# A key stage with four out banks, three squares on ScalarE, later transposes and a merged ratio operation

## The diff under test

Four things in the key stage. The out products of a chunk go to four PSUM banks (4 to 7) in place of two used twice, and the receptance products use the banks in the other order. Squares of key groups 0, 2 and 7 are done on ScalarE, from the relu's output, with semaphores of their own; the other five stay on VectorE. The transposes of chunk i+1 stand one key group later. The numerator and denominator of a unit are one VectorE operation on 2 x 512 elements in place of two on 512. With that goes a new order of the units, squares, mixes and evacuations in VectorE's, ScalarE's, GpSimd's and the load queue's lists: a pass ends its own four units, where before the last was ended in the next pass.

```diff
--- before.py
+++ after.py
@@ -154,7 +154,8 @@
     C_y, C_x, C_so = sems("C_y", 2), sems("C_x", 3), sems("C_so", 3)
     C_wo, C_x1, C_st, C_pl, C_ap = (sem("C_" + n) for n in ("wo", "x1", "st", "pl", "ap"))
     C_tp, C_ev, C_cy, C_dn, C_mx = (sem("C_" + n) for n in ("tp", "ev", "cy", "dn", "mx"))
-    C_mk, C_re, C_sq, C_fo = sem("C_mk"), sem("C_re"), sem("C_sq"), sems("C_fo", 4)
+    C_mk, C_re, C_fo = sem("C_mk"), sem("C_re"), sems("C_fo", 4)
+    C_sv, C_sa = sem("C_sv"), sem("C_sa")
     C_mr, C_sg, C_ro = sem("C_mr"), sem("C_sg"), sems("C_ro", 2)
 
 
@@ -246,7 +247,7 @@
         e.wait_ge(W_ld[u % 2], 16 * (u // 2 + 1))
         e.wait_ge(W_in, u + 1)
         if u >= 1:
-            e.wait_ge(W_nd, 3 * u)
+            e.wait_ge(W_nd, 2 * u)
             e.wait_ge(W_cp, u)
         for a in range(2):
             e.tensor_tensor_scan(AB[:, a, 0:513], dw[:, b:b + 1].to_broadcast([128, 513]),
@@ -255,17 +256,15 @@
     def w_ratio(e, u):
         w, b = wt2[u % 2], u % DC
         e.wait_ge(W_sc, 2 * u + 2)
-        e.scalar_tensor_tensor(w[:, 1, 8:520], w[:, 1, 8:520], eu[:, b:b + 1], AB[:, 1, 0:512],
-                               ALU.mult, ALU.add).then_inc(W_nd, 1)
-        e.scalar_tensor_tensor(w[:, 0, 8:520], w[:, 0, 8:520], eu[:, b:b + 1], AB[:, 0, 0:512],
-                               ALU.mult, ALU.add).then_inc(W_nd, 1)
-        e.wait_ge(W_nd, 3 * u + 2)
+        e.scalar_tensor_tensor(w[:, 0:2, 8:520], w[:, 0:2, 8:520], eu[:, b:b + 1],
+                               AB[:, 0:2, 0:512], ALU.mult, ALU.add).then_inc(W_nd, 1)
+        e.wait_ge(W_nd, 2 * u + 1)
         e.scalar_tensor_tensor(w[:, 2, 8:520], w[:, 2, 8:520], 1.0, w[:, 0, 8:520], ALU.add,
                                ALU.mult).then_inc(W_nd, 1)
 
     def w_recip(e, u):
         w = wt2[u % 2]
-        e.wait_ge(W_nd, 3 * u + 3)
+        e.wait_ge(W_nd, 2 * u + 2)
         e.activation(w[:, 2, 8:520], w[:, 2, 8:520], AF.Ln).then_inc(W_ln, 1)
         e.wait_ge(W_ln, 2 * u + 1)
         e.activation(w[:, 2, 8:520], w[:, 2, 8:520], AF.Exp, scale=-1.0).then_inc(W_ln, 1)
@@ -655,6 +654,20 @@
 
 
 
+    ACT_SQ = (0, 2, 7)
+
+    def wait_square(e, n):
+
+        i, g = n // 8, n % 8
+        before = sum(h < g for h in ACT_SQ)
+        if g in ACT_SQ:
+            e.wait_ge(C_sa, len(ACT_SQ) * i + before + 1)
+        else:
+            e.wait_ge(C_sv, (8 - len(ACT_SQ)) * i + g - before + 1)
+
+    def out_bank(i, q, oh):
+        return bank[6 + oh if i == 0 else 6 - 2 * q + oh]
+
     def c_x_load(e, k):
         if k >= 3:
             e.wait_ge(C_ap, k - 2)
@@ -673,7 +686,7 @@
 
     def c_fk_store(e, i, g):
         n = 8 * i + g
-        e.wait_ge(C_sq, n + 1)
+        wait_square(e, n)
         e.dma_start(fk2_d[i, :, 2 * g:2 * g + 2, :, :].rearrange("p b q x -> p (b q x)"),
                     fst[n % 4]).then_inc(C_fo[n % 4], 16)
 
@@ -681,7 +694,7 @@
         c_y_load(e, 1)
         for i in range(NC):
             v = c_unit(i)
-            if v <= NU:
+            if i == 0:
                 w_store(e, v - 1)
             if v < NU:
                 if i == 0:
@@ -696,7 +709,6 @@
             if v < NU:
                 w_store(e, v)
                 w_load(e, v + 2)
-            if v < NU:
                 w_store(e, v + 1)
                 w_load(e, v + 3)
             if i < NC - 2:
@@ -710,6 +722,7 @@
                 w_store(e, v + 2)
                 if v + 4 < NU:
                     w_load(e, v + 4)
+                w_store(e, v + 3)
 
     def wkv_parts_stored(e):
         for j in range(2):
@@ -729,10 +742,10 @@
             if v < NU:
                 w_init(e, v)
                 w_carry(e, v)
+                w_init(e, v + 1)
             if i < NC - 1:
                 c_factors(e, i + 1)
             if v < NU:
-                w_init(e, v + 1)
                 w_carry(e, v + 1)
                 w_init(e, v + 2)
                 w_carry(e, v + 2)
@@ -777,7 +790,7 @@
                     e.wait_ge(w_fk[g], 16)
                 n = 8 * i + g
                 if n >= 2:
-                    e.wait_ge(C_sq, n - 1)
+                    wait_square(e, n - 2)
                 else:
                     e.wait_ge(A_er, 8 * NA)
                 for j in range(4):
@@ -786,19 +799,20 @@
                                        fwk_sb[g][:, kc, j * 128:j * 128 + 128], mk2[i % 2][:, kc, :],
                                        start=(kc == 0), stop=(kc == DC - 1))
                 ins.then_inc(C_mk, 1)
-                if 2 <= g < 6 and i < NC - 1:
-                    c_transpose(e, i + 1, (g - 2,))
+                if 3 <= g < 7 and i < NC - 1:
+                    c_transpose(e, i + 1, (g - 3,))
             if i == 0:
                 e.wait_ge(w_fr, 16)
             for q in range(2):
                 for oh in range(2):
-                    if i < NC - 1:
-                        if q == 0:
-                            e.wait_ge(C_ev, 8 * (i + 1) + 6 + 2 * oh)
-                        else:
-                            e.wait_ge(C_x1, 4 * (i + 1) + 3 + oh)
+                    if i == NC - 1:
+                        e.wait_ge(C_sg, 4 * (i - 1) + 2 * q + oh + 1)
+                    elif q == 0:
+                        e.wait_ge(C_x1, 4 * (i + 1) + oh + 1)
+                    else:
+                        e.wait_ge(C_ev, 8 * (i + 1) + 6 + 2 * oh)
                     for kc in range(DC):
-                        ins = e.matmul(bank[4 + 2 * q + oh],
+                        ins = e.matmul(bank[6 - 2 * q + oh],
                                        mr2[i % 2][:, kc, q * 128:q * 128 + 128],
                                        fwr_sb[:, kc, oh * 512:oh * 512 + 512], start=(kc == 0),
                                        stop=(kc == DC - 1))
@@ -811,14 +825,16 @@
         e.wait_ge(C_y[i % 2], 16 * (i // 2 + 1))
         for q in range(2):
             for oh in range(2):
-                if q == 1:
-                    e.wait_ge(C_x1, 4 * i + oh + 1)
+                if i >= 2:
+                    e.wait_ge(C_sg, 4 * (i - 2) + 2 * q + oh + 1)
+                elif i == 1 and q == 1:
+                    e.wait_ge(C_ev, 6 + 2 * oh)
                 elif i == 1:
                     e.wait_ge(C_x1, 3 + oh)
-                elif i >= 2:
-                    e.wait_ge(C_sg, 4 * (i - 2) + 3 + oh)
+                elif q == 1:
+                    e.wait_ge(C_x1, oh + 1)
                 for kc in range(DC):
-                    ins = e.matmul(bank[6 + oh], yc2[i % 2][:, kc, q * 128:q * 128 + 128],
+                    ins = e.matmul(out_bank(i, q, oh), yc2[i % 2][:, kc, q * 128:q * 128 + 128],
                                    wo_sb[:, kc, oh * 512:oh * 512 + 512], start=(kc == 0),
                                    stop=(kc == DC - 1))
                 ins.then_inc(C_wo, 1)
@@ -830,10 +846,8 @@
                 e.wait_ge(C_ev, 8 * i + 2 * t - 2)
             elif i == 0:
                 e.wait_ge(A_er, 8 * NA)
-            elif i == 1:
-                e.wait_ge(C_ev, 6 + 2 * t)
             else:
-                e.wait_ge(C_sg, 4 * (i - 2) + t + 1)
+                e.wait_ge(C_x1, 4 * i + 3 + t)
             for d in range(2):
                 dc = 2 * t + d
                 for q in range(2):
@@ -849,7 +863,7 @@
             if oh == 0:
                 e.wait_ge(C_x[k % 3], 16 * (k // 3 + 1))
             e.wait_ge(C_wo, 4 * i + g + 1)
-            e.scalar_tensor_tensor(x1t[k % 3][:, o], bank[6 + oh], 1.0, x1t[k % 3][:, o], ALU.mult,
+            e.scalar_tensor_tensor(x1t[k % 3][:, o], out_bank(i, g // 2, oh), 1.0, x1t[k % 3][:, o], ALU.mult,
                                    ALU.add).then_inc(C_x1, 1)
 
     def c_relu2(e, i, g):
@@ -859,7 +873,7 @@
             e.wait_ge(C_fo[n % 4], 16 * (n // 4))
         b = 2 * (g % 2)
         e.scalar_tensor_tensor(fst[n % 4], ps[:, b:b + 2, :].rearrange("p b x -> p (b x)"), 0.0,
-                               rt2[n % 2], ALU.max, ALU.mult).then_inc(C_sq, 1)
+                               rt2[n % 2], ALU.max, ALU.mult).then_inc(C_sv, 1)
 
     def c_mix(e, i, dc):
         n = 8 * i + dc
@@ -881,27 +895,22 @@
         e.wait_ge(A_mr, 8 * NA)
         for dc in range(DC):
             c_mix(e, 0, dc)
-        w_y(e, NU // 4 - 1)
+        w_y(e, c_unit(0) - 1)
         for i in range(NC):
             v, more, w = c_unit(i), i < NC - 1, c_unit(i) < NU
-            if more:
-                c_x1(e, i + 1, (0, 1))
-            if i >= 1 and v <= NU:
-                w_y(e, v - 1)
             if w:
                 w_scan(e, v)
             if more:
+                c_x1(e, i + 1, (0, 1))
+            if w:
+                w_ratio(e, v)
+            if more:
                 c_x1(e, i + 1, (2, 3))
             if w:
-                w_ratio(e, v)
-            c_relu2(e, i, 0)
-            if w:
                 w_scan(e, v + 1)
+                w_ratio(e, v + 1)
+                w_y(e, v)
             c_relu2(e, i, 1)
-            if w:
-                w_y(e, v)
```

(42 more changed lines are left out.)

## The program it belongs to

```python
out = wkv(w, time_first, k, v)      # recurrence along time, a numerator / a denominator
x = x + out * sr @ w_output         # sr = sigmoid(r)
xn2 = layer_norm(x, ln2_w, ln2_b)
lx2 = time_shift(xn2)
fk = (xn2 * f_time_mix_k + lx2 * (1.0 - f_time_mix_k)) @ f_w_key
fr = (xn2 * f_time_mix_r + lx2 * (1.0 - f_time_mix_r)) @ f_w_recept
vk = jnp.square(jax.nn.relu(fk)) @ f_w_value
x = x + jax.nn.sigmoid(fr) * vk
```

## Baseline

| what | value |
|---|---|
| time, median of 3 runs | 2823.85 us (2820.83 to 3129.38) |
| the profiled execution: time, span of its slowest core | 2805.26 us, 2803.7 us |
| busy over the span: PE, DVE, ACT, POOL | 92%, 49%, 29%, 8% |
| stretch 536 to 680 us: PE, DVE, ACT busy of 144.00 us; granted clock | 127.88, 112.26, 77.11 us; 0.94 |
| stretch 820 to 960 us: PE, DVE, ACT busy of 140.00 us; granted clock | 126.92, 114.44, 75.61 us; 0.95 |
| stretch 1180 to 1320 us: PE, DVE, ACT busy of 140.00 us; granted clock | 138.04, 68.37, 61.30 us; 1.00 |
| L955, the relu on ScalarE, 128x1024 f32, mean | 1019 ns |
| L258 and L260, the two halves of the ratio, 128x512 f32, mean in 840 to 891 us | 748 and 749 ns |

### Its profile

One profiled execution on the slowest core, in us unless ns is written; L12 is line 12 of the kernel. 1 busy time (PEld: TensorE's weight loads), 2 busy tenths in 40 slices (PEclk: granted clock), 3 DMA queues, 4 the chain that ended last, 5 costly groups with the idle time before them and its releaser, 6 DMA issues.

```text
span 2803.7 us, 46875 instructions; the slowest of 8 cores (2779.5 to 2803.7 us)
## 1 busy us (share of the span) xinstructions
PE 2568.6 (92%) x16896; PEld 1674.0 (60%) x16896; DVE 1370.9 (49%) x2048; ACT 826.4 (29%) x1222; POOL 237.0 (8%) x633
## 2 busy tenths in 40 slices
PE   4689996598889898999899999999999999999998
PEld 2244442366666666777344444687777777777775
DVE  4488884588787787643344444322222222222222
ACT  5456552355555555543000000111111111111110
POOL 2011111111101111100000000000000000000000
PEclk9899998799999999999999999999999999999999
DMA  9956658755454454647799987731111111111210
GB/s 187 217 180 218 210 188 190 188 179 176 163 183 174 161 184 170 179 131 179 223 247 257 246 243 227 210 59 46 47 57 42 39 38 38 38 46 39 63 37 31
DMA packets 276598, 401.57 MB, mean 143 GB/s; under 512 B 51088, under 2 KB 153488, under 8 KB 276368
## 3 DMA queue, kind: packets, MB, share of 16 engines
q1 hardware_dynamic: 210384, 253.85, 28.5%
q0 software_dynamic: 25088, 46.14, 10.7%
q10 hardware_dynamic: 40896, 98.58, 9.7%
HBM read 276.87 MB, written 159.38 MB: 156 GB/s over the span
## 4 chain that ended last, share of the span: by engine, by line
PE 63%; DVE 13%; DMA 12%; issue 6%; ACT 3%; POOL 1%; DVEq 1%; ACTq 1%; SPq 0%; POOLq 0%
PE psum L1218 24%; PE psum L1090 13%; PE psum L1232 12%; PE psum L785 8%; DMA arena<-w_d 3%; DMA arena<-fk_d 3%; DMA w_d<-arena 3%; DVE arena L252 3%; PE psum L461 2%; DVE arena L476 2%; PE psum L821 2%; DMA arena<-x 2%; DVE arena L861 1%; PE psum L801 1%; DVE arena L483 1%
## 5 line engine op out<-in xcount | busy, mean ns | idle before, releaser
L1218 PE MATMUL psum<-arena 128*128 128x256 bf16 x6144 | 674.6, 273 | 4.1 <-DVE arena L1121 4.1
L1218 PEld LDWEIGHTS psum<-arena 128*128 128x128 bf16 x6144 | 601.8, 98 | 77.8 <-issue 4.5
L785 PE MATMUL psum<-arena 128*128 128x256 bf16 x4096 | 481.1, 279 | 50.3 <-DVE arena L861 49.5
L785 PEld LDWEIGHTS psum<-arena 128*128 128x128 bf16 x4096 | 406.6, 100 | 117.5 <-issue 59.3
L1090 PE MATMUL psum<-arena 128*128 128x512 bf16 x1920 | 422.2, 383 | 19.7 <-DMA arena<-fk_d 19.7
L461 PE MATMUL psum<-arena 128*128 128x512 bf16 x1536 | 351.9, 386 | 39.1 <-DVE arena L476 16.9
L1250 DVE SCALAR_TENSOR_TENSOR arena<-psum,arena 128x512 bf16<-128x512 f32 x192 | 132.8, 692 | 505.6 <-PE psum L1218 501.4
L1244 ACT ACTIVATE arena<-psum 128x512 bf16<-128x512 f32 x192 | 115.0, 599 | 841.1 <-PE psum L1218 841.1
L1090 PEld LDWEIGHTS psum<-arena 128*128 128x128 bf16 x1920 | 189.1, 99 | 252.8 <-issue 31.7
L1232 PE MATMUL psum<-arena 128*128 128x512 bf16 x1536 | 334.0, 379 | 0.0
L461 PEld LDWEIGHTS psum<-arena 128*128 128x128 bf16 x1536 | 151.4, 99 | 219.1 <-issue 57.1
(11 more groups left out here) (94 smaller groups left out, 1944.3 us busy)
## 6 DMA issues: line engine op xcount, KB each, us to landing
w_d<-arena SPq DMA_DIRECT2D x192, 256.0 KB, 3.0
arena<-w_d SPq DMA_DIRECT2D x64, 768.0 KB, 5.7
arena<-x SPq DMA_DIRECT2D x68, 512.0 KB, 8.3
fk_d<-arena ACTq DMA_DIRECT2D x128, 256.0 KB, 3.1
arena<-fk_d SPq DMA_DIRECT2D x32, 1024.0 KB, 10.0
x_tm<-arena ACTq DMA_DIRECT2D x32, 512.0 KB, 3.8
arena<-x_tm SPq DMA_DIRECT2D x32, 512.0 KB, 11.0
y_tm<-arena ACTq DMA_DIRECT2D x32, 512.0 KB, 7.5
```

The lines of the kernel that those rows point to most:

```text
L785: ins = e.matmul(fkb[2 * (g % 2) + j // 2][:, :, j % 2, :], fwk_sb[g][:, kc, j * 128:j * 128 + 128], mk2[i % 2][:, kc, :], start=(kc == 0) ...
L1218: ins = e.matmul(bank[2 * (n % 2) + w][:, 256 * j:256 * j + 256], (wg_sb, wu_sb)[w][:, kc, hc * 128:hc * 128 + 128], yf[i % 2][:, kc, :], ...
```

## Expected

TensorE was taken to set the key stage's end, with idle waits. Savings of 4 to 5.6 us in 12 passes, some 4 us in the first and 3.7 us behind the units gave 55 to 75 us: 2760 us, range 2732 to 2797.

## On the chip

Change in run time: -1.7%.

The changed kernel takes 2773.55 us (median). Its ratio to the kernel before is 0.9826, 95% interval 0.9800 to 0.9851: 49 us faster by the 2823.85 us of before. Runs in which one die was disturbed are left out of every ratio here.

What follows compares the result with a forecast made beforehand.

Steps and rivals of the forecast that it cites:

- the four-bank out products take away the wait for VectorE to empty a bank: 12 waits of 1.7 us: Key stage, out products: four banks remove TensorE's 12 waits of 1.7 us, and results can wait longer on VectorE.
- The squares: Key stage: three squares moved to ScalarE take 3 x 1.2 = 3.7 us off VectorE; ScalarE has room.
- The merge: Units on VectorE: the merged ratio operation saves under 0.3 us a unit and alone hardly counts.
- the third key group would wait for the first square: Key stage, new order: that square stands behind scan, sums and reciprocal, so the gain isn't complete.
- where the remaining wait of about 2 us still costs clock: Key-stage pass: 47.7 us in this case, 46 us otherwise, by adding up VectorE's order.
- The term that was too large: Key stage: a shorter pass saves 4 to 5.6 us in each of 12 passes.
- The first pass: Key stage's first pass: some 4 us saved, added to the 12 passes' saving.
- the pass behind the units: Key stage, first pass after the units end: 3.7 us saved.
- faster by over 2%: Whole kernel's time: chance 0.58, against 0.38 for within 2% and 0.04 for slower.
- The other side: ScalarE's in-order queue makes three groups a pass wait 3 us more; freed waits given back, time 2850 us; slower 0.04.

## Afterwards

### Why the prediction was right in direction, and wrong in cause and size

**The outcome's main cause is the new order of the units**, taken with the later transposes and the merged ratio operation. It alone, with squares on VectorE and two out banks, brings a pass with units from 51.60 to 48.97 us and the kernel to a ratio of 0.988. On top of it the three squares on ScalarE bring 1.1 us a pass with two banks and 1.8 us with four. In the old order they bring 0.25 us, less than the scatter of the cores (50.4 to 52.4 us). The four banks bring nothing in either order: alone they left the time at 1.000 of the kernel before, and the changed kernel with two banks took 0.984 against 0.983. TensorE's waits in a pass say the same (mean of passes 1 to 11 and of eight cores): 5.7 us in the kernel before, 5.8 us with the four banks alone, 5.7 us with the squares alone, 3.7 us with the order alone, 2.4 us in the changed kernel.

**How the order does it.** In the kernel before a unit's product came late, so the load into its buffer and the scan that needs that load came late, and the square of key group 3 stood behind that scan in VectorE's list. One pass of that kernel, which opens at 841.52 us, VectorE first and then TensorE's waits before the out products, the third and the sixth key group:

```profile
862.66 0.68 DVE L279 SCALAR_TENSOR_TENSOR arena<-arena 128x512 bf16<-128x512 f32 x1
...
869.90 2.35 DVE L252 TENSOR_TENSOR_SCAN arena<-arena 128x513 f32<-128x513 f32 x2 [3.09 <-DMA arena<-w_d]
872.16 1.20 DVE L861 SCALAR_TENSOR_TENSOR arena<-psum,arena 128x1024 bf16<-128x1024 f32 x1
```

```profile
846.25 3.61 PE L821 MATMUL psum<-arena 128*128 128x512 bf16 x16 [1.11 <-DVE arena L852]
...
858.91 5.32 PE L785 MATMUL psum<-arena 128*128 128x256 bf16 x32 [2.06 <-DVE arena L861]
...
873.50 3.65 PE L785 MATMUL psum<-arena 128*128 128x256 bf16 x32 [0.98 <-DVE arena L861]
```

In the mean of passes 1 to 11 of the profiled core the product (L279) starts 21.8 us into the pass and the square (L861) ends at 32.8 us. With the order alone the product starts at 17.9 us and the square ends at 29.9 us; with the squares alone it is 20.6 and 32.5 us, hardly earlier than before. So the wait before the sixth group, 0.8 to 4.3 us a pass, goes by the order: with the order alone 0.2 and 0.3 us are left of it, in two of 11 passes. No wait of TensorE stood before a transpose in the kernel before, so the later transposes took none away there. The Trainium skill, page "TensorE: Matmul & The Clock Gate", section "Architectural detail: the array is 16× 32×32, not 1× 128×128", calls the queues of ScalarE and VectorE strictly first in, first out. The trace agrees: in the pass shown the square's relu ended at 869.3 us, and the square starts at 872.16 us, behind the scan.

**The step that failed** is "the four-bank out products take away the wait for VectorE to empty a bank: 12 waits of 1.7 us". It counted a wait's length as its worth. With the banks alone, in passes 1 to 11 of the profiled core, that wait of 1.7 us in the mean went, and the next one, before the third key group, grew from 1.8 to 3.7 us. The reading that fits is that both waits hang on one chain, VectorE's and ScalarE's work on a pass, which the banks don't shorten. The order of the units, which brought 2.6 of the 3.95 us a pass, had no gain of its own in the forecast; it stood there only as what holds the first square back.

**The squares**: 3.7 us less on VectorE is right (3 of 8 operations of 1.22 us), but freed time on an engine that waits for a load is not a gain; with the squares alone VectorE's waits for unit loads and start values before its scans grew from 35.4 to 94.7 us between 586 and 1111 us. In the new order with all squares on VectorE the third unit's scan waits for its load in 3 of 11 passes with two banks and in none with four, and there 1.1 and 1.8 of the 3.7 us became gain. **The merge** saves 0.14 us a unit, 1.53 to 1.39 us from its start to the next operation's: right that it hardly counts.

**Right**: that the third key group would wait for the first square (35.1 us in 13 waits in the whole key stage), and the length of a pass "where the remaining wait of about 2 us still costs clock", 47.7 us, measured 47.65. That the two agree so closely is in part luck: the 47.7 us were added up along VectorE's order, with about 3 us of waiting for a load, while in the pass read VectorE idled 6.5 us for the load and TensorE's wait was for ScalarE. Behind the 2.31 us wait the granted clock of the next 3.5 us was 0.67, part of the stretch at 1.2 GHz, and 64 matmuls took 8.81 us, where 64 took 7.15 us at 1.00 just before the wait. The Trainium skill, in the same page's section "HAM oscillation — how this bites in real kernels", describes a loop that pays so behind each of its waits, which are drawn there some 3 to 5 us long. The trace agrees that the price comes back pass after pass, in all 11 of the profiled core, and shows it behind shorter waits, of 2.0 to 2.7 us.

**The size**: 55 to 75 us were forecast, 49 us measured. The term that was too large is the pass: 4 to 5.6 us were given, and the lower end came (3.95 us), as the clock was lost behind the wait in every pass of the profiled core. The sum also took it 12 times and added the first pass by itself, where passes 1 to 11 are eleven; with eleven it gives 52 to 69 us. The first pass gave 1.7 us in place of 4, the pass behind the units 3.5 us, about the 3.7 given. So the time lies in the range, but "faster by over 2%" at 0.58 was too much for a sum whose lower end is 55 of 2824 us, 1.9%.

**The other side** ("ScalarE's queue holds relu and square behind sums and reciprocals", three waits a pass grown by 3 us) happened to one group of eight. Putting relu and square of that group ahead of ScalarE's second sums gave 0.8 us a pass more.

What stays open: which move within the order counts most, since the merged ratio operation and the later transposes went with it in every run of the new order.

### What to carry to other kernels

A wait is worth its length only if the chain behind it is shorter too: where several waits of one engine hang on the same chain of other engines, freeing one makes the next longer, as with the four banks. Time taken off an engine is a gain only if that engine wasn't going to wait for a load anyway; first move up the operation that frees the buffer, then lighten the engine. When the pass of a steady loop is forecast, reckon with the price of the lower clock behind each wait of some 2 us that is left: in the changed kernel it was paid in nearly every pass, in the kernel before behind fewer than half of such waits.

### What the runs showed of the hardware that was not expected

Three waits of 1.08, 0.94 and 0.96 us in a pass left TensorE at full clock (32 matmuls in 3.65 us behind each, granted clock 1.00), while one wait of 2.31 us cost 1.66 us more behind it. Waits of about 2 us went either way in the kernel before: behind one of 2.01 us the 16 matmuls of an out half took 5.30 us, behind others 3.61 us. Over the eight cores, in passes 1 to 11, slower matmuls stood right behind 67 of 157 waits of 2.0 to 2.8 us there, and behind 84 of 86 in the changed kernel. The length alone doesn't decide: with the four banks alone, 32 matmuls behind a wait of 3.65 us took 3.65 us, at a granted clock of 1.00. The load of a unit was not steady either: from issue to the scan that it released took 5.9 us in one pass of the kernel before and 9.6 us in one of the changed kernel.
